# Rows of W and quarters of x in transfers of 32 partitions, W from two queues

### What is the reference?

```python
out = jnp.einsum('bnr,bor->bno', jnp.einsum('bni,bri->bnr', x, B[ids]), A[ids])   # y
routing = softmax(y @ gate_w.T)                 # 8 experts
in_scale, out_scale = routing @ in_channel_scale, routing @ out_channel_scale
return x + y * in_scale @ sign(weight).T * out_scale + bias
```

### What was edited?

Every 1 MB transfer of W and x, and the stores of the output quarters, are cut into four of 32 partitions (`BANDS`, in the order 0, 2, 1, 3). For W, SP issues bands 0 and 1 and ScalarE's queue (ACT) bands 2 and 3: rows 0 and 1 at its start, rows 2 and 3 once A has landed, and row w + 4 after the sign of row w. The quarters of x and of the output stay with SP. The last quarter of the last entry is stored as before. Counts of the semaphores go from 16 to 64 for each quarter.

```diff
+    BANDS = [slice(b * CT, (b + 1) * CT) for b in (0, 2, 1, 3)]
...
             def load_x(src, par, q):
-                sp.dma_start(xb[:, par, :, q * QW:(q + 1) * QW],
-                             src[:, :, q * QW:(q + 1) * QW]).then_inc(x_in[par][q], 16)
+                for rows in BANDS:
+                    sp.dma_start(xb[rows, par, :, q * QW:(q + 1) * QW],
+                                 src[rows, :, q * QW:(q + 1) * QW]).then_inc(x_in[par][q], 16)
...
-                sp.dma_start(xb[:, 1, w % 4, :], w_v[w]).then_inc(w_in[w % 4], 16)
+                for rows in BANDS[0::2]:
+                    sp.dma_start(xb[rows, 1, w % 4, :], w_v[w, rows]).then_inc(w_in[w % 4], 16)
...
-                    sp.dma_start(here[:, :, q * QW:(q + 1) * QW],
-                                 xb[:, k.par, :, q * QW:(q + 1) * QW]).then_inc(stored[k.par][q], 16)
+                    for rows in BANDS:
+                        sp.dma_start(here[rows, :, q * QW:(q + 1) * QW],
+                                     xb[rows, k.par, :, q * QW:(q + 1) * QW]).then_inc(stored[k.par][q], 16)
                     if ahead2:
 
-                        sp.wait_ge(stored[k.par][q], k.half(16, 16))
+                        sp.wait_ge(stored[k.par][q], k.half(64, 64))
                         load_x(after, k.par, q)
...
+            def load_w(w):
+                for rows in BANDS[1::2]:
+                    act.dma_start(xb[rows, 1, w % 4, :], w_v[w, rows]).then_inc(w_in[w % 4], 16)
+
+            load_w(0)
+            load_w(1)
+            act.wait_ge(a_in, 16)
+            load_w(2)
+            load_w(3)
             for w in range(WT):
-                act.wait_ge(w_in[w % 4], 16 * (w // 4 + 1))
+                act.wait_ge(w_in[w % 4], 64 * (w // 4 + 1))
                 if w >= 2:
                     act.wait_ge(wtr_done, 2 * (w - 1))
                 nc.scalar.activation(sgn[:, w % 2, :], xb[:, 1, w % 4, :], ACT.Sign).then_inc(sign_ok, 1)
+                if w + 4 < WT:
+                    act.wait_ge(sign_ok, w + 1)
+                    load_w(w + 4)
```

More of the change, by code:

```diff
@@ L355, in _ @@
                     split = par == 1 and q == Q - 1
-                    sp.wait_ge(stored[par][q], 16 * (NB // 2 + (T - 1 if split else 0)))
+                    n = 64 * NB // 2
+                    sp.wait_ge(stored[par][q], n + (0 if not split else 16 * T - 64))
         @block.gpsimd
@@ L903, in _ @@
             transpose_w(3)
-            transpose_x(0, 0, 16, None)
+            transpose_x(0, 0, 64, None)
             transpose_x(1, 0, None, None)
             def transpose_x0(u):
-                transpose_x(u, 0, 16 if u % CQ == 0 else None, u - 1)
+                transpose_x(u, 0, 64 if u % CQ == 0 else None, u - 1)
             def transpose_x1(u):
-                transpose_x(u, 1, 16 if u == 0 else None, C + u - 1)
+                transpose_x(u, 1, 64 if u == 0 else None, C + u - 1)
             for w in range(4, WT + 4):
@@ L974, in transpose @@
                             if u < C:
-                                loaded = k.half(16, 16 + 16 * k.par) if u % CQ == 0 else None
+                                loaded = k.half(64, 64 + 64 * k.par) if u % CQ == 0 else None
                                 transpose_x(u, 1 - k.par, loaded, k.at(C, C + u - 1))
                             else:
-                                loaded = k.half(16, 32) if u == C else None
+                                loaded = k.half(64, 128) if u == C else None
                                 transpose_x(u - C, k.par, loaded, k.at(C, C + u - 1))
```

### What does the profiler show before the change?

How to read it: one execution, slowest core, us unless ns; L and a number is a source line. 1 busy time by engine, 2 the same in 40 slices (tenths; PEclk the granted TensorE clock), 3 DMA queues, 4 the chain that set the end, 5 groups by cost and what they waited for, 6 DMA issues and landing times.

```text
span 431.6 us, 7095 instructions
## 1 busy us (share of the span) xinstructions
PE 391.4 (91%) x2134; PEld 208.8 (48%) x2135; DVE 217.2 (50%) x427; ACT 211.4 (49%) x355; POOL 244.3 (57%) x229
## 2 busy tenths in 40 slices
PE   0798999998999999899899999899899999898894
PEld 0785656654444444445444555445444555353331
DVE  5673443245843245355833254356732353457785
ACT  1657866475644333366534433466543524454442
POOL 3360209999963973349964883169946754174021
PEclk9999999999999999999999999999999999999898
DMA  7999994705763434446664253455672255442356
GB/s 258 415 408 412 412 369 129 277 0 196 274 215 133 162 129 162 164 148 225 242 222 167 97 194 107 185 187 202 230 256 103 92 194 176 134 180 97 146 201 239
DMA packets 40943, 87.80 MB, mean 203 GB/s; under 512 B 4698, under 2 KB 5850, under 8 KB 38618
## 3 DMA queue, kind: packets, MB, share of 16 engines
q1 hardware_dynamic: 40922, 87.53, 55.5%
HBM read 53.67 MB, written 33.55 MB: 202 GB/s over the span
## 4 chain that ended last, share of the span: by engine, by line
PE 69%; issue 9%; ACT 7%; DVE 6%; DMA 6%; SPq 1%; ACTq 1%; DVEq 0%
PE ps_m L845 22%; PE ps_pre L997 17%; PE ps_x_T L822 10%; PE ps_p_T L831 8%; DMA x_rows<-in_L_ffn_weight_dram 6%; ACT scaled L580 4%; PE ps_oscale L995 4%; PE ps_pre L845 3%; DVE x_rows L788 2%; DVE ps_pre L797 2%; ACT x_T L502 2%; PE ps_p_T L839 1%; PE ps_pre L865 1%; PE ps_oscale L865 1%; ACT scaled L528 1%
## 5 line engine op out<-in xcount | busy, mean ns | idle before, releaser
L429 POOL TENSOR_TENSOR x_rows<-x_rows,bias_rows 128x512 f32<-128x512 f32 x128 | 158.7, 1276 | 48.9 <-PE ps_x_T L822 37.4
L797 DVE TENSOR_TENSOR ps_pre<-ps_pre,scaled 128x512 f32<-128x512 f32 x124 | 86.6, 698 | 170.9 <-ACT scaled L580 117.6
L997 PE MATMUL ps_pre<-m_rows,p_T 128*128 128x512 f32 x256 | 134.2, 605 | 7.3 <-DVE x_rows L788 6.8
L502 ACT ACTIVATE x_T<-ps_x_T 128x512 f32<-128x512 f32 x128 | 74.8, 597 | 125.0 <-PE ps_x_T L822 105.8
L845 PE MATMUL ps_m<-sign_w_T,g_parts 128*128 128x512 f16 x448 | 103.7, 379 | 3.3 <-ACT scaled L580 3.3
L580 ACT ACTIVATE scaled<-ps_oscale 128x512 f32<-128x512 f32 x128 | 76.2, 596 | 28.6 <-PE ps_oscale L995 27.7
L822 PEld LDWEIGHTS ps_x_T<-ident,x_rows 128*128 128x128 f32 x512 | 60.3, 140 | 57.3 <-issue 50.1
L788 DVE TENSOR_TENSOR x_rows<-ps_pre,x_rows 128x512 f32<-128x512 f32 x124 | 83.9, 681 | 0.0
L822 PE MATMUL ps_x_T<-ident,x_rows 128*128 128x128 f32 x512 | 76.1, 276 | 0.5 <-issue 0.2
L845 PEld LDWEIGHTS ps_m<-sign_w_T,g_parts 128*128 128x128 f16 x448 | 42.4, 98 | 60.5 <-issue 17.4
L455 POOL TENSOR_TENSOR g_parts<-g_full,g_parts 128x512 f16<-128x512 f32 x24 | 27.9, 1164 | 65.0 <-ACT g_parts L496 65.0
(11 more groups left out here) (111 smaller groups left out, 199.7 us busy)
## 6 DMA issues: line engine op xcount, KB each, us to landing
x_rows<-in_x_dram SPq DMA_DIRECT2D x32, 1024.0 KB, 5.1
out_dram<-x_rows SPq DMA_DIRECT2D x31, 1024.0 KB, 4.2
x_rows<-in_L_ffn_weight_dram SPq DMA_DIRECT2D x16, 1024.0 KB, 10.9
a_cols<-in_L_cond_A_dram SPq DMA_DIRECT2D x1, 1024.0 KB, 6.2
m_rows<-in_L_cond_B_dram SPq DMA_DIRECT2D x1, 1024.0 KB, 8.8
bias_rows<-in_L_ffn_bias_dram SPq DMA_DIRECT2D x1, 1024.0 KB, 9.7
out_dram<-x_rows SPq DMA_DIRECT2D x4, 256.0 KB, 3.7
out_scale_stack<-p_T SPq DMA_DIRECT2D x9, 32.0 KB
```

The source lines that it names most:

```text
L429: nc.gpsimd.tensor_tensor(xs, xs, biasb[:, q * QW:(q + 1) * QW], ALU.add).then_inc(xbias_ok, 1)
L502: nc.scalar.activation(xT[:, u % XTB], psT[:, u % 2, :].rearrange("p (t n) -> p t n", t=T), ACT.Copy).then_inc(xT_ok, 1)
L797: V.tensor_tensor(to, pre, by, ALU.mult).then_inc(mul_done, 1)
L997: mm(psPre[:, bank(k, s)], pT[:, k.par, t, :], m[:, sl], start=True, stop=True).then_inc(pre_done, 1)
```

### How fast was the old version?

| | before |
|---|---|
| time, median of 2 runs | 432.67 us (431.81 to 433.53) |
| profiled execution, its own time | 433.4 us |
| profiled execution, span | 431.6 us |
| TensorE (PE) busy | 391.4 us (91%) |
| POOL / DVE / ACT busy | 244.3 / 217.2 / 211.4 us |
| moved by DMA | 87.80 MB, mean 203 GB/s |
| chain that ended last: PE, issue, ACT, DVE, DMA | 69%, 9%, 7%, 6%, 6% |

### What was expected?

The prediction took transfers to bound the W stage until about 32 us, then TensorE, with ScalarE only just ahead. It summed 432.7 + 1.5 + 1.5 + 1 = 436.7 us and predicted 436 us, 431 to 446 us in 8 of 10 cases.

### Did it help?

Slower: a run takes 8.3% more time than it did.

The changed kernel takes 468.65 us (466.96 and 470.35), 1.083 times the time of before (95% interval 1.079 to 1.087): 36 us slower, and well outside the range of the prediction.

What follows compares the result with a forecast made beforehand.

Steps and rivals of the forecast that it cites:

- two queues bring no rate: W stage: bytes and DMA engines stay the same and are already full at 412 GB/s, so nothing is taken off.
- The rival: W stage: 32-partition transfers drop 412 to some 320 GB/s, 12 us longer, about 445 us; slower by over 2% had 0.23.
- The adapter matrix A lands up to 2.5 us later: Before TensorE's start: 1 MB of W from ScalarE's queue flows beside A; some 1 us hides, 1.5 us is added.
- ScalarE's issues: W stage: two issues after each sign, about 0.7 us for each of twelve rows; 1 to 2 us show, 1.5 summed.
- half rows that arrive apart: W stage: halves of one row land apart because only one of the queues carries x too; 1 us more.
- about 5 us are spare: Eight entries: store and load land perhaps 2.5 us later, but the load has about 5 us spare, so nothing is added.

### Why was the prediction wrong?

The main cause of the 36 us is the rate of the transfers in the W stage. It fell from 412 to 245 GB/s because each transfer of 32 neighbouring partitions reaches only one half of the partitions of SBUF. With the same number of transfers of the same size, from the same two queues, but each over all 128 partitions, the kernel took 438.6 us instead of 468.7 us. With bands of 32 partitions spread over all 128 (every fourth one) the rate while the DMA engines were full was 399 to 418 GB/s and the time 442.5 us. With bands of 32 spread inside one half (every second partition of 0 to 63 or of 64 to 127) the rate stayed at 244 GB/s, the first slot began as late as in the changed kernel (117.1 beside 117.2 us), and the one execution took 474.4 us. Why the transfers to the two halves, which are in flight together, don't fill each other's gaps was not tried.

The Trainium skill, page "SBUF — State Buffer", section "Door 1: The DMA port swizzle", states that partitions 0 to 31 reach 8 of SBUF's 16 ports, 0 to 63 no more than those, and only a range with both halves reaches all 16. The trace agrees in the halves, 244 GB/s against 399 to 418; no run here looks at a port itself.

Step by step:

- *The bytes and the DMA engines stay the same, and they are already full, so two queues bring no rate.* This is the step that failed. That two queues bring no rate held, but the sum went on as if none could be lost: the rate of the transfers stood in it with 0 us. A full DMA share says that the engines have work, not at what rate: it is 1.03 at 412 GB/s and 1.04 at 245 GB/s. By the windows of before, 23.1 MB were moved in the first 60 us (18 us at 320 and 42 us at 412 GB/s). At the rates after (18 us at 210, 42 at 245, 12 at 254, 16 at 260, the rest at 251) the same bytes need 95 us. These 35 us are nearly the delay of the first slot, 84.5 to 117.2 us.
- *The rival: the bands don't reach the rate of whole transfers; 412 falls to some 320 GB/s, 12 us, about 445 us.* Its mechanism was right; its size was a third of what came, since 320 GB/s was the rate of a start with other gaps in it and had nothing to do with a band. The chance of 0.23 for a kernel slower by over 2% was too low: no row read from the trace of before shows the rate of transfers that cover part of the partitions while the DMA engines are full, so that rate was unknown and should have had the larger share.
- *The adapter matrix A lands up to 2.5 us later, since half rows of W flow beside it, 1.5 us of it felt.* VectorE's maximum over A starts at 13.5 us instead of 7.8 us. With all partitions in each transfer it starts at 11.3 us, with every fourth partition at 10.3 us. So 2.5 to 3.5 us come without the low rate, and the other 2 to 3 us go with it.
- *ScalarE's issues cost 0.7 us for a row and 1 to 2 us in all, half rows that arrive apart 1 us.* The two issues and the wait for the sign before them hold ScalarE about 0.9 us. The terms on A, on issuing and on half rows summed to 4 us. With the low rate taken out of the change, it costs 5.2 us (all partitions, 438.6 against 433.4 us) or 9.1 us (every fourth partition, 442.5 us, with slower issues). So this part of the sum is near the first of these, and it is the small part. But that kernel also moved 385 instead of 412 GB/s, and no run measures the terms one by one, so how much of the nearness is luck stays open.
- *In the eight entries store and load land 2.5 us later, and about 5 us are spare, so nothing is added.* They take 0.9 us longer (348.0 against 347.1 us). The spare time was overrated: TensorE waits up to 1.4 us for x in three places, where the kernel before shows no such wait. One of them in its timeline:

```profile
143.28 0.65 PE L841 MATMUL ps_x_T<-ident,x_rows 128*128 128x128 f32 x4 [1.40 <-DMA x_rows<-in_x_dram]
```

  But the DMA engines' share in the entries was 0.48 before, and that leaves room: with the bands it is 0.64 at nearly the same bytes a second (170 GB/s before, 173 after).

Both parts of the change do harm. W in bands with x whole took 462.7 to 467.6 us; x in bands with W whole took 445.5 us against 433.4 us. From one queue instead of two, the bands of W took 458.3 us against 432.3 us for the kernel before, so the second queue is not needed for the loss. Between these two forms of W lie 3 to 8 us of loss. With one queue VectorE's maximum over A starts at 7.8 us, as before, and with two at 14.3 us; how much of the 3 to 8 us that is, beside ScalarE's issues and the queues, was not measured.

### What carries over to other kernels?

Where a stage lives on the rate of its transfers, cut a transfer along the free dimension or by tiles, not into blocks of neighbouring partitions. Pieces spread over all 128 partitions kept 385 to 418 GB/s here, and pieces inside one half 244 to 265 GB/s. A DMA share near 1 proves no rate; read the GB/s beside it, and when a change alters the shape of transfers in a stage where they are the limit, ask first which rows show that shape at full load. If none does, the range has to reach down to such a fall as that from 412 to 245 GB/s.

### What did the runs show of the hardware?

- Every fourth partition is about as good a shape for the rate as whole transfers (399 to 418 GB/s against 409 to 412 GB/s), but its issues take longer: two from ScalarE's queue 1.38 us, against 0.84 us for two of neighbouring partitions. TensorE waited 7.3 us for ScalarE's signs there, against 1.7 us before.
- ScalarE's first eight issues hold it for 14.4 us in the changed kernel, the wait for A among them, and the load of its function table comes behind them:

```profile
0.77 14.43 ACTq L533 DMA_DIRECT2D x_rows<-in_L_ffn_weight_dram  x8
15.23 1.28 ACT L544 ACT_TABLE_LOAD   x1 [15.10 <-issue]
16.53 1.91 ACT L544 ACTIVATE scaled<-x_rows 128x2048 f16<-128x2048 f32 x1
```

  The first sign starts at 16.53 us, against 11.25 us before, where the table was loaded at 0.77 us.
- TensorE's granted clock fell in the slow W stage. In the changed kernel TensorE is busy 5.07 of the 10 us from 20 to 30 us; from 30 to 40 us it is granted the lower level, 1.2 GHz, all the time:

```profile
20.00:30.00 10.00, 5.07 (x54) 4.79 (x50) 6.16 (x12) 3.85 (x3) 3.74 (x4) 0.93 1.00 250
30.00:40.00 10.00, 8.75 (x48) 8.57 (x48) 3.23 (x5) 1.24 (x2) 1.92 (x2) 0.50 1.06 240
```

  The kernel before keeps 1.00 throughout this stage, and so does the one whose transfers all cover 128 partitions. The clock doesn't make the low rate: from 60 to 72 us it is at 1.00, and the transfers move 254 GB/s. What the slower products add to the time was not separated.
